# Store order of x1, place of the last scatter-adds and row gathers, and order of the final pass in an eight-expert layer kernel

## The edit

SyncE stores group 0 and 1 as before (float32, then bf16), then the bf16 copies of groups 2 and 3, then the float32 ones of groups 2 and 3. Its explicit wait for all scatter-adds goes; the wait for `xsel` stays, whose gathers wait for them. GpSimd waits for each group's float32 store just before the two weight loads that reuse that group's slots, instead of for all four first. The scatter-adds of expert 6 move from before the load of piece 126 to before that of piece 121, and the gathers of the last expert's rows from behind all loads to before that of piece 123. VectorE takes the statistics of the first 8 chunks of x2 before it waits for `xsel`, of the next 4 and the first 12 shifts before the last expert's first half, and the last 4 chunks alternately with the second half.

```diff
-            for g in range(NG):
+            def store_x1(g):
                 sync.wait_ge(s_norm, 4 * (g + 1))
                 sync.dma_start(
                     out=x1acc[512 * g:512 * (g + 1), :].rearrange("(c p) d -> p c d", p=128),
                     in_=xn[g]).then_inc(s_x1st[g], 16)
+
+            def store_x1b(g):
                 sync.wait_ge(s_nb, 4 * (g + 1))
                 sync.dma_start(
                     out=x1bf[512 * g:512 * (g + 1), :].rearrange("(c p) d -> p c d", p=128),
                     in_=x1b[g]).then_inc(s_x1b, 16)
 
-            sync.wait_ge(s_gsc, 16 * NS * (E - 1))
+            for g in range(2):
+                store_x1(g)
+                store_x1b(g)
+            for g in range(2, NG):
+                store_x1b(g)
+            for g in range(2, NG):
+                store_x1(g)
+
             sync.wait_ge(s_xsel, 16 * NS)
...
+            def last_rows():
+                gpsimd.wait_ge(s_ext, NS * E)
+                gpsimd.wait_ge(s_gsc, 16 * NS * (E - 1))
+                for sN in range(NS):
+                    gpsimd.indirect_dma_start(
+                        xsel[sN // 2][:, sN % 2, :], None,
+                        x1acc, IOA(idx2[(E - 1) % 2][:, sN:sN + 1], 0),
+                    ).then_inc(s_xsel, 16)
...
-            for g in range(NG):
+            for g in range(1, NG):
                 gpsimd.wait_ge(s_x1st[g], 16)
-            for gi in range(8, RING):
-                wload(gi)
+                wload(6 + 2 * g)
+                wload(7 + 2 * g)
             for gi in range(RING, E * NPC):
                 e, k = divmod(gi - RING, NPC)
-                if k == 0 and e > 0:
+                if k == 0 and 0 < e < E - 1:
                     scatter_adds(e - 1)
+                if k == 11 and e == E - 2:
+                    scatter_adds(e)
+                if k == 13 and e == E - 2:
+                    last_rows()
                 wload(gi)
...
-            gpsimd.wait_ge(s_ext, NS * E)
-            gpsimd.wait_ge(s_gsc, 16 * NS * (E - 1))
-            for sN in range(NS):
-                gpsimd.indirect_dma_start(
-                    xsel[sN // 2][:, sN % 2, :], None,
-                    x1acc, IOA(idx2[(E - 1) % 2][:, sN:sN + 1], 0),
-                ).then_inc(s_xsel, 16)
...
             b2_copy(E - 1)
+
+            def fin_var(i):
+                sN = S_ORDER[1][i]
+                last_half(1, i)
+                vector.bn_aggr(fin_mv[:, sN, :], fin_st[:, sN, :]).then_inc(s_fvar, 1)
+
+            for c in range(8):
+                stats2(c)
             vector.wait_ge(s_xsel, 16 * NS)
...
             vector.wait_ge(s_b2v, NS * E)
+            for c in range(12):
+                if c + 8 < 12:
+                    stats2(c + 8)
+                shift_of(c)
             for i in range(NS):
                 last_half(0, i)
-            def fin_var(i):
-                sN = S_ORDER[1][i]
-                last_half(1, i)
-                vector.bn_aggr(fin_mv[:, sN, :], fin_st[:, sN, :]).then_inc(s_fvar, 1)
-
-            stats2(0)
-            for c in range(NCH):
-                if c + 1 < NCH:
-                    stats2(c + 1)
+            for c in range(12, NCH):
+                stats2(c)
                 shift_of(c)
-                if c in (10, 13):
-                    fin_var((c - 10) // 3)
+                if c % 2 == 1:
+                    fin_var((c - 13) // 2)
```

## The computation

```python
def _L0_ffn_ref(x, Wg, W1, b1, W2, b2):
    B, S, H, E, K, F = (4, 2048, 1024, 8, 512, 4096)
    logits = jnp.einsum('bsh,eh->bse', x, Wg)
    Sm = jnp.swapaxes(jax.nn.softmax(logits, axis=-1), 1, 2)
    G, I = jax.lax.top_k(Sm, K)
    ex = jnp.take_along_axis(x[:, None, :, :], I[..., None], axis=2)
    h1 = jax.nn.gelu(jnp.einsum('bekh,ehf->bekf', ex, W1) + b1[None, :, None, :])
    out = jnp.einsum('bekf,efh->bekh', h1, W2) + b2[None, :, None, :]
    out = G[..., None] * out
    new_x = jnp.zeros_like(x).at[jnp.arange(b)[:, None, None], I].add(out)
    return new_x

x = _layernorm(x + _L0_attn_ref(x, ...), axis=-1)
x = _layernorm(x + _L0_ffn_ref(x, ...), axis=-1)
```

## The kernel as it stood

| What | us |
|---|---|
| three timed runs: lowest, median, highest | 1112.0, 1152.2, 1175.39 |
| profiled execution, its own time | 1112.28 |
| span of its slowest core (core 4) | 1110.4 |
| spans of its other cores | 1091.5 to 1106.3 |
| PE busy | 985.4 (89%) |
| DMA engines busy with the software queue | 84.6% |
| a weight piece (`ring<-w`), issue to landing, median | 43.9 |
| TensorE's granted clock, mean | 0.935 |

### Profiler output for the unedited kernel

One profiled execution on the slowest core, in us unless ns is written; L12 is line 12 of the kernel. 1 busy time (PEld: TensorE's weight loads), 2 busy tenths in 40 slices (PEclk: granted clock), 3 DMA queues, 4 the chain that ended last, 5 costly groups with the idle time before them and its releaser, 6 DMA issues.

```text
span 1110.4 us, 13225 instructions; the slowest of 8 cores (1091.5 to 1110.4 us)
## 1 busy us (share of the span) xinstructions
PE 985.4 (89%) x4999; PEld 452.4 (41%) x4999; DVE 250.2 (23%) x679; ACT 278.3 (25%) x419; POOL 210.5 (19%) x244
## 2 busy tenths in 40 slices
PE   3883149999999999999999999899999999999990
PEld 1331024444444444444444444344444444444440
DVE  3577736210110020112011201120112011100283
ACT  1343023301330133013311231013201330133064
POOL 0267020200320030303020302021202202020101
PEclk9685559999999999999999999899999999999995
DMA  9989979999999999999999999999999999998595
GB/s 273 328 178 225 282 184 169 167 180 184 172 163 187 173 173 161 189 172 169 163 186 175 173 164 181 178 172 165 178 181 171 165 168 182 174 170 141 179 352 240
DMA packets 39390, 210.55 MB, mean 190 GB/s; under 512 B 4448, under 2 KB 4960, under 8 KB 22304
## 3 DMA queue, kind: packets, MB, share of 16 engines
q0 software_dynamic: 26432, 161.51, 84.6%
q1 hardware_dynamic: 12464, 47.92, 12.9%
q10 hardware_dynamic: 432, 0.27, 0.1%
HBM read 306.17 MB, written 37.75 MB: 310 GB/s over the span
## 4 chain that ended last, share of the span: by engine, by line
PE 66%; DMA 13%; DVE 6%; another core or an unknown queue 6%; issue 3%; SPq 2%; POOL 1%; ACT 1%; DVEq 0%; ACTq 0%; POOLq 0%
PE bank L759 34%; PE bank L782 28%; DMA exg<-x1bf,idx 8%; DMA x1bf<-exT 2%; DMA cf_s<-cf 2%; SPq L376 1%; PE bank L698 1%; DMA exT<-x1acc,idx 1%; PE bank L510 1%; DVE half_st L1129 1%; DVE half_st L1130 1%; POOL exg L412 1%; PE bank L516 1%; DVE ring L882 1%
## 5 line engine op out<-in xcount | busy, mean ns | idle before, releaser
L759 PE MATMUL bank<-exT,ring 128*128 128x512 bf16 x2048 | 449.5, 380 | 1.6 <-ACT exT L1282 1.6
L782 PE MATMUL bank<-ring,big 128*128 128x512 bf16 x1920 | 422.3, 380 | 0.0
L759 PEld LDWEIGHTS bank<-exT,ring 128*128 128x128 bf16 x2048 | 198.5, 98 | 241.7 <-issue 7.9
L782 PEld LDWEIGHTS bank<-ring,big 128*128 128x128 bf16 x1920 | 187.4, 98 | 221.8 <-issue 2.8
L1293 ACT ACTIVATE big<-bank,b1f 128x512 bf16<-128x512 f32 x256 | 175.9, 687 | 314.6 <-PE bank L759 313.5
L404 POOL DMA_DIRECT2D ring<-w x128 | 74.1, 594 | 518.3 <-PE bank L782 341.3
L1282 ACT ACTIVATE exT<-bank 128x1024 bf16<-128x1024 bf16 x32 | 32.8, 1024 | 393.0 <-PE bank L698 393.0
L1123 DVE SCALAR_TENSOR_TENSOR outsb<-bank,G,outsb 128x512 f32<-128x512 f32 x56 | 42.1, 751 | 374.9 <-PE bank L782 374.9
L412 POOL DMA_INDIRECT exg<-x1bf,idx x32 | 34.2, 1068 | 197.4 <-DVE idx L978 156.3
L994 DVE CAST b2bc<-bank 128x512 bf16<-128x512 f32 x16 | 11.1, 692 | 224.4 <-PE bank L706 224.2
L427 POOL DMA_INDIRECT x1acc<-outsb,idx x28 | 52.0, 1858 | 10.4 <-issue 9.5
(11 more groups left out here) (201 smaller groups left out, 381.9 us busy)
## 6 DMA issues: line engine op xcount, KB each, us to landing
ring<-w POOLq DMA_DIRECT2D x128, 1024.0 KB, 43.9
ring<-x1acc SPq DMA_DIRECT2D x16, 512.0 KB, 11.3
out<-ring SPq DMA_DIRECT2D x16, 512.0 KB, 8.8
big<-xT SPq DMA_DIRECT2D x3, 2048.0 KB, 16.2
ring<-x SPq DMA_DIRECT2D x3, 2048.0 KB, 22.3
x1acc<-ring SPq DMA_DIRECT2D x3, 2048.0 KB, 38.0
big<-xT SPq DMA_DIRECT2D x2, 1024.0 KB, 12.8
outsb<-x SPq DMA_DIRECT2D x1, 2048.0 KB, 25.5
```

Of the source, the lines that this page charges most:

```text
L759: mm = tensor.matmul(bank[kk % 2][:], slot[gi % RING][:, kt, 128 * jj:128 * (jj + 1)], exT2[e % 2][:, kt * KSEL:(kt + 1) * KSEL], start=(k ...
L782: mm = tensor.matmul(PS4[sN][:], h1T(8 * q + f)[:, 128 * sN:128 * (sN + 1)], slot[gi % RING][:, f, :], start=(q == 0 and f == 0), stop=(q ...
```

## Expected

The prediction took TensorE to bound the kernel between its ends; 10 us at the front and 10 at the end made 20 of 1112.3 us (1.8%). Off the lowest run that gave 1092, off the median 1132; it said 1125, range 1085 to 1148.

## Timing with the edit

New time over old: 1.0123, so slower.

The changed kernel is slower by 1.2%, clear of the noise and inside the forecast's class "within 2%". Ten runs of each gave a median of 1124.33 us (1121.31 to 1126.08) against 1112.19 us before, and the ratio is 1.0123, with a 95% interval of 1.0104 to 1.0143. The kernel before had a median of 1152.2 us over its first three runs; over ten it is 1112.19.

What follows compares the result with a forecast made beforehand.

Steps and rivals of the forecast that it cites:

- within 2%: Whole kernel: forecast class of a time less than 2% faster or slower than before, given a chance of 0.49.
- the front: Before expert 0's matmuls: bf16 store lands earlier, so its row gather starts sooner; 11.8 us less some 2, so 10.
- the end: After TensorE's last matmul: earlier scatter-adds and row gathers shorten the tail by 11 us; with 1.84 and stalls, gives 10.
- my 5 to 7: Behind TensorE's last matmul: vector, scalar and issue work left before the last output rows, 5 to 7 us, not 17.7.
- The rival I named: Last weights: delayed pieces reach TensorE late, 7 us each for some five; about 1137 us; slower by over 2%: 0.08.
- My 3 us for such stalls: Last weights: 3 us taken off the gain, as pieces 121 to 127 issue later and share engines with x2.
- My 11.8 us: Expert 0's gather: from its indices being there at 135.3 to the bf16 store's landing at 147.1, a wait to be saved.
- 2 us for sharing the DMA engines: Expert 0's gather: some 2 us taken off the front's gain because the gather runs beside the two moved float32 stores.

## Looking back

### Why the prediction was wrong

I forecast a gain of 20 us: 10 at the front (before expert 0) and 10 at the end (after the last expert's matmuls of its first 512 output columns, its first halves). It came out as a loss of 12.1 us (1112.19 to 1124.33, ratio 1.0123 with an interval of 1.0104 to 1.0143).

The main cause is VectorE's new program order in the last expert. It puts eight statistics, the row adds, four more statistics and twelve shifts ahead of the four instructions that empty TensorE's banks, so TensorE stands idle 28.4 to 33.2 us on every core. That order alone, put into the kernel before, cost 2.4% (ratio 1.0236, 1.0209 to 1.0264), with gaps of 31.0 to 37.3 us; with the old order put back into the changed kernel the gap was gone and the ratio 0.9953 (0.9935 to 0.9971). With the four instructions moved ahead of the twelve shifts only, and the eight statistics left in front of them, gaps of 5.5 to 17.9 us stayed, so the statistics, which wait for x2's loads, and the shifts both had a part in it.

**The step that failed: the end.** Two of its terms were wrong: the gain was read from a wait that was worth little, and VectorE's work ahead of the first halves, which turned the gain into a loss, was put at nothing. On the first, I said that the last output rows "wait for the pass over x2, which could not begin before" the scatter-adds and the rows had landed. That was read off the chain of one core, the slowest, where that wait did come last. The other cores of the same trace contradict it as a price. In core 3 of the kernel before, the gathers of the last expert's rows were issued by 1011.8 us, 26 us ahead of the end of the first halves at 1037.8, and x2's loads at 1025.0. It still took 53.7 us from the end of the first halves to the end of the span. On core 4, where the landed adds came last, it took 56.1. So the wait was worth 2.4 us and not 11. What fills the 53.7 us is the pass over x2 itself, as core 3 of the kernel before shows:

```profile
1032.75 0.75 DVE L1144 SCALAR_TENSOR_TENSOR outsb<-bank,G,exg 128x512 f32<-128x512 f32 x1 [2.81 <-PE bank L782]
...
1039.64 0.69 DVE L1129 BATCH_NORM_STATS2 half_st<-ring 128x6 f32<-128x512 f32 x1 [0.17 <-DVE e_sb L1149]
...
1070.07 0.16 DVE L1135 SCALAR_TENSOR_TENSOR shift<-mv,rstd 128x1 f32<-128x1 f32 x1 [0.73 <-ACT rstd L1303]
```

VectorE takes the first halves out of the banks as they end and is through 1.8 us behind the last of them (1039.6). The sixteen chunks take until 1070.2, at 1.6 us each with two of the second halves among them, and the last rows are issued at 1082.7. Moving the scatter-adds and rows alone left 53.8 to 54.0 us on all eight cores.

**What I priced at nothing: VectorE's time.** The 17.7 us between TensorE's end and the last issue did fall to 5.0, near my 5 to 7. But the work that left the tail has to run somewhere, and I took VectorE's time ahead of the first halves as free, without adding up what would run there and what it would wait for. In the old order that pass runs beside TensorE's second halves, 27.8 us long, and only 17 us of it stick out behind them. In the new order its greater part runs in front of them while TensorE stands still. The balance per core, in means: 30.1 us more of gap and 2.3 us of slower matmuls against 12.3 us of shorter tail, 20 us in all. The same diff that shows the tail's order also shows `last_half(0, i)` behind twelve calls that each need ScalarE; I did not lay that sequence beside the 1055 us at which TensorE would want its banks.

**The rival I named** was late weights, and that was the wrong way to be slower: the last seven 1 MB pieces (121 to 127) went out up to some 40 us later and x2's loads ran beside them, yet TensorE never waited for one, neither in the changed kernel nor with VectorE's order put back. My 3 us for such stalls were not needed.

**The front** was right in kind and too large. The gather of expert 0's rows was issued at 134 to 136.5 us, as forecast. The bf16 store did not land near 125, as I had it: on three cores it was still what the gather waited for last, until 136.0 to 136.5, 1.5 to 1.8 us after the indices were there; on the other five the indices came last. My 11.8 us were those of core 4, the slowest; over the eight cores the gather went out 9.5 us earlier. And I allowed 2 us for sharing the DMA engines with the float32 stores, where the gather took 5.5 us longer in the mean (5.9 to 10.8 us on core 4). The stores were indeed still under way: GpSimd saw the first of them land only at 144.9 us in core 3. That they are the whole reason is not shown, since no run took them away. The matmuls start 4.1 us earlier on average instead of 10.

**The middle.** I began with "between its two ends the kernel is bound by TensorE", and this is not quite so. Behind expert 0's first matmul, TensorE waited 1.6 to 9.3 us in the kernel before for later experts' gathered rows, depending on the core, and 1.1 to 10.2 us in the changed one. The change did nothing about these waits (889.1 and 889.3 us for the middle, in means), but the slowest core of each kernel is the one that waited longest, so they count in the time.

**The time itself.** 1125 us lay close to the measured 1124.3, by luck: it lay between 20 us off the lowest run of before and 20 us off a median of 1152 us, which ten runs put at 1112.

### What to carry to other kernels

Before an instruction is moved ahead in an engine's queue, list what then stands behind it and who waits for that: idle time in front of the instruction that releases the bottleneck's buffers is free only for work that is over, its own waits included, when the bottleneck wants them. With the old order VectorE did stand idle 34.8 us there (core 3); what was put there waited for x2's loads and for ScalarE and ran over. Put the release first (here the four first halves) and let everything that feeds only the tail follow, even if that lengthens the tail, as long as it is by less than the stall. And take the price of a wait from all cores: a core on which the wait did not come last shows at once what the end takes without it, here 53.7 against 56.1 us.

### What the runs showed of the hardware

- A gap of about 30 us on TensorE cost its length and 1.7 to 2.9 us more: in the changed kernel 128 matmuls took 29.5 to 30.7 us behind the gap, 27.79 us before with none, with the granted clock at 0.50 in the first 5 us (core 3). Behind shorter gaps, of 10.0 to 17.9 us, the same matmuls took 1.8 to 2.4 us more, so the price did not grow in step with the gap.
- Four scatter-adds behind a pause of 39 us in weight issues had landed 12.9 us after the last one's issue (975.8 to 988.7, core 3 after). Behind a queue of weights it took 44.2 us on the same core (962.9 to 1007.1) and 51.9 us on core 4 (979.4 to 1031.3), both before.
- The stretch between expert 0's first matmul and the end of the last expert's first halves differs between the cores of one run by 11 us before (884.1 to 895.4) and 13 us after (884.1 to 896.9). It goes with TensorE's waits for the rows that each expert gathers: the four longest stretches before have 5.5 to 9.3 us of these waits and the others 1.6 to 2.2; after, the four longest have 5.1 to 10.2 us and the others 1.1 to 3.3. Why the gathers land later on some cores was not tried.
- A gather of expert 0's rows took 3.6 to 5.9 us from issue to landing in the kernel before and 7.5 to 11.6 us in the changed one, where two float32 stores of 2 MB were under way: the weight loads that wait for them went out at 144.9 and 159.3 us in core 3 (medians of each core's four gathers).
